# Gathers issued behind the squares, the values' product moved, next x rounded earlier in the turn

## The edit

On GpSimd the copy of the next gather's indices is made at the head of the turn, the squares come before the copy of the places, and the two gathers are issued behind the squares, ahead of the root mean square, instead of at the end of the turn. On TensorE the values' product stands behind the experts' second product, and the last hidden product is whole. On VectorE the bias of queries and keys comes between the two halves of the maxima, and the values and the next x are rounded ahead of the residual.

```diff
# GpSimd
+            def next_toks(t):
+                if not (isinstance(t, int) and t == 0):
+                    wait("xg_loaded", t * (16 * US))
+                nc.gpsimd.tensor_copy(toks[:, :], tok_of[:, bass.ds(t * US, US)]).then_inc(s["toks_ready"], 1)
+
+            def gather(t):
+                wait("toks_ready", t + 1)
                 for n in range(US):
                     nc.gpsimd.indirect_dma_start(
...
             def turn(i, base, ahead=2):
                 steps[0] = 0
+                if ahead >= 2:
+                    next_toks(i + 2)
+                keys_and_x(i)
+                if ahead >= 1:
+                    squares(i + 1)
                 next_places(i)
-                keys_and_x(i)
+                if ahead >= 2:
+                    wait("gT_ps", i + 2)
+                    gather(i + 2)
                 if ahead >= 1:
                     rms_norm(i + 1, base)
                 if ahead >= 2:
                     stage(i + 2)
                 expert_rows(i)
-                if ahead >= 2:
-                    wait("gT_ps", i + 2)
-                    gather(i + 2, base)
# VectorE
             def turn(e, i, last, ahead=2):
                 steps[0] = 0
+                merge_blocks(i)
+                if ahead >= 1:
+                    bias_qk(i + 1)
                 maxima(i)
-                if ahead >= 1:
-                    bias_qk(i + 1)
...
                 attention_rows(i)
                 if ahead >= 1:
+                    values(i + 1)
                     split(i + 1, 1)
                 attention_lo(i)
+                if ahead >= 2:
+                    hi_lo_x(i + 2)
                 residual(i)
                 if ahead >= 1:
                     keep_k(i + 1)
                     split(i + 1, 2)
-                    values(i + 1)
-                if ahead >= 2:
-                    hi_lo_x(i + 2)
# TensorE
                 scores(i, first)
-                pe.wait_ge(s["v_ready"], i + 1)
-                if ahead >= 1:
+                if ahead >= 1:
+                    pe.wait_ge(s["acc_done"], i + 1)
                     project_qk(i + 1)
                     transpose_rows(i + 1)
                 expert_pair(i, e)
+                if ahead >= 1:
+                    pe.wait_ge(s["qk_biased"], i + 2)
+                    project_v(i + 1)
                 transpose_exp(i, 0)
...
+                if ahead >= 1:
+                    pe.wait_ge(s["v_ready"], i + 2)
                 project_out(i)
                 if ahead >= 1:
-                    hidden(i + 1, 3, 0, HIDDEN * 3 // 4)
-                    pe.wait_ge(s["acc_done"], i + 2)
-                    project_v(i + 1)
-                    hidden(i + 1, 3, HIDDEN * 3 // 4, HIDDEN)
+                    hidden(i + 1, 3)
```

More of the change, by code:

```diff
@@ L200, in attention_and_experts @@
             gap_ready gap_exp wtop_ready xs_ready xT_ps xT_ready qk_ps qk_biased sq_ready ss_ready qw_ready
-            qkn_ready v_ps v_ready qkT_ps khalo_ready q_kept k_kept s_ps max_ready
+            qkn_ready v_ps v_ready qkT_ps khalo_ready q_kept k_kept s_ps merged max_ready
             exp_done pT_ps pT_low pT_high rlw_ready l_ps l_kept pv_ps at_ready aTh_ready aT_ready o_ps acc_done xres_loaded
             xres_ready xg_loaded gT_ps gTh_ready gT_ready h_ps h_evicted h_split y_ps y_evicted y_stored
-            y_free gathered0 gathered1 gathered2 gathered3 combined stored0 stored1 stored2
+            toks_ready y_free gathered0 gathered1 gathered2 gathered3 combined stored0 stored1 stored2
             stored3""".split()
@@ L391, in stage, with squares, rms_norm @@
                 nc.gpsimd.tensor_copy(xs[:, :], xn_all[:, bass.ds(t, 1), :]).then_inc(s["xs_ready"], 1)
-            def rms_norm(t, base):
+            def squares(t):
                 pool.wait_ge(s["qk_biased"], t + 1)
                 nc.gpsimd.tensor_tensor(sq, qkb[:, :], qkb[:, :], ALU.mult).then_inc(s["sq_ready"], 1)
+            def rms_norm(t, base):
                 wait("ss_ready", t + 1)
@@ L409, in _ @@
             stage(0)
-            def gather(t, base):
-                step(nc.gpsimd.tensor_copy(toks[:, :], tok_of[:, bass.ds(t * US, US)]), base)
-                pool.sem_inc(s["pool_held"], 1)
+            def next_toks(t):
[4 more added lines that the diff above has]
+                wait("toks_ready", t + 1)
                 for n in range(US):
@@ L423, in _ @@
             steps[0] = 0
-            gather(0, base0)
+            next_toks(0)
+            gather(0)
+            squares(0)
+            next_toks(1)
             rms_norm(0, base0)
             wait("gT_ps", 1)
-            gather(1, base0)
-            base0 += 4
+            gather(1)
+            base0 += 2
             def expert_rows(u):
@@ L457, in turn @@
                 expert_rows(i)
-                if ahead >= 2:
-                    wait("gT_ps", i + 2)
-                    gather(i + 2, base)
             turn(0, base0)
             with pool.Fori(1, NT - 2) as i:
-                turn(i, base0 + i * 3)
-            base0 += (NT - 2) * 3
+                turn(i, base0 + i * 2)
+            base0 += (NT - 2) * 2
             turn(NT - 2, base0, ahead=1)
@@ L796, in _, with merge_blocks, maxima @@
             base += steps[0]
-            PER = 1 + 1 + 1 + 1 + 1
-            def maxima(t):
+            PER = 1 + 1 + 1 + 1
+            blocks = S[:, :, :].rearrange("p j (u k) -> p (j u) k", k=P)
+            def merge_blocks(t):
                 dve.wait_ge(s["s_ps"], t + 1)
                 dve.sem_inc(s["dve_held"], 1)
[L801 to L805, removed]
+                V.copy_predicated(blocks[:, :, 0:WIN], later[:, :].bitcast(I32).unsqueeze(1).to_broadcast([P, NU, WIN]),
+                                  blocks[:, :, WIN:P]).then_inc(s["merged"], 1)
+            def maxima(t):
+                dve.wait_ge(s["merged"], t + 1)
+                V.tensor_reduce(nmax[:, :], blocks[:, :, 0:WIN], AX.X, ALU.max, negate=True).then_inc(s["max_ready"], 1)
             def expert_evicted(u):
@@ L855, in turn @@
                 steps[0] = 0
-                maxima(i)
+                merge_blocks(i)
                 if ahead >= 1:
                     bias_qk(i + 1)
+                maxima(i)
                 if last:
```

## What the kernel has to compute

```python
xn = _layernorm(x)
q, k, v = (heads(xn @ w + b) for w, b in ((wq, bq), (wk, bk), (wv, bv)))
q, k = _rmsnorm(q, qn_w), _rmsnorm(k, kn_w)
attn = softmax(where(invalid, -inf, q @ k.T / sqrt(D)))      # causal, 64 keys
a = attn @ v @ wo + bo
topk_vals, topk_idx = top_k(xn @ Wr.T, 2)
sort_idx = argsort(topk_idx.reshape(-1)); rev = sort_idx // 2
chunks = xn[rev].reshape(8, -1, 256)
eo = einsum(gelu(einsum(chunks, W1)), W2)
out = x + a + zeros.at[rev].add(eo * sw)
```

## Where the time went without the edit

| what | value |
|---|---|
| time, median of three runs | 1528.26 us |
| profiled execution | 1517.97 us |
| its span | 1516.2 us |
| TensorE busy | 1329.7 us (88%) |
| VectorE busy | 1156.1 us (76%) |
| ScalarE busy | 993.1 us (66%) |
| GpSimd busy | 988.1 us (65%) |
| GpSimd's power operation, one | 5458 ns, 64 of them |

### One profiled run, no edit

One profiled execution on the slowest core, in us unless ns is written; L12 is line 12 of the kernel. 1 busy time (PEld: TensorE's weight loads), 2 busy tenths in 40 slices (PEclk: granted clock), 3 DMA queues, 4 the chain that ended last, 5 costly groups with the idle time before them and its releaser, 6 DMA issues.

```text
span 1516.2 us, 42875 instructions
## 1 busy us (share of the span) xinstructions
PE 1329.7 (88%) x15407; PEld 1229.6 (81%) x15408; DVE 1156.1 (76%) x2075; ACT 993.1 (66%) x3191; POOL 988.1 (65%) x925
## 2 busy tenths in 40 slices
PE   6758999999999999899999999999999999999910
PEld 6637998899888998889889988888888989898900
DVE  7686777877778777777787777877687777777788
ACT  4546776777677776677676777667677767676610
POOL 6306777677777776777667776777766776677600
PEclk9868999999999999999999999999999999999965
DMA  9601001111110111101110002111111111111089
GB/s 299 216 17 47 29 31 56 63 35 35 62 53 27 35 35 62 55 28 31 62 62 31 29 30 86 35 35 35 55 52 35 35 62 48 32 35 35 29 307 365
DMA packets 68556, 102.66 MB, mean 68 GB/s; under 512 B 7592, under 2 KB 50096, under 8 KB 68528
## 3 DMA queue, kind: packets, MB, share of 16 engines
q1 hardware_dynamic: 47536, 60.33, 11.7%
q0 software_dynamic: 12288, 33.57, 7.0%
q10 hardware_dynamic: 8704, 8.39, 1.6%
HBM read 68.71 MB, written 33.55 MB: 67 GB/s over the span
## 4 chain that ended last, share of the span: by engine, by line
PE 34%; issue 26%; DVE 18%; DMA 11%; POOL 9%; POOLq 1%; DVEq 1%; SPq 1%; ACT 1%; ACTq 0%
PE ffn_ps L1083 12%; PE hidden_ps L1031 9%; DMA xy<-normed_rows,toks 7%; POOL expert_rows L434 4%; DMA out_dram<-raw 3%; DVE scores_ps L802 3%; PE scores_ps L1111 3%; DVE hl L728 2%; PE attn_ps L931 2%; PE scores_ps L1090 2%; POOL sq L396 2%; PE hidden_ps L1017 1%; DVE qkb L690 1%; DVE ss L694 1%; DVE scratch L755 1%
## 5 line engine op out<-in xcount | busy, mean ns | idle before, releaser
L399 POOL TENSOR_TENSOR rms<-rms,minus_half 128x32 f32<-128x32 f32 x64 | 349.3, 5458 | 5.3
L1031 PE MATMUL hidden_ps<-gTh,w1h 128*128 128x256 f32 x1024 | 309.3, 302 | 1.5 <-issue 1.5
L554 ACT ACTIVATE scratch<-scores_ps,nmax 128x64 f32<-128x64 f32 x1024 | 303.6, 355 | 8.9 <-DVE nmax L804 8.4
L1083 PE MATMUL ffn_ps<-w2h,hh 128*128 128x256 f32 x1024 | 294.8, 288 | 0.0
L1083 PE MATMUL ffn_ps<-w2h,hl 128*128 128x256 f32 x1024 | 288.9, 282 | 0.0
L1083 PE MATMUL ffn_ps<-w2l,hh 128*128 128x256 f32 x1024 | 288.8, 282 | 0.0
L1031 PE MATMUL hidden_ps<-gTl,w1h 128*128 128x256 f32 x1024 | 287.0, 280 | 0.0
L1031 PE MATMUL hidden_ps<-gTh,w1l 128*128 128x256 f32 x1024 | 286.5, 280 | 0.0
L530 ACT ACTIVATE hf<-hidden_ps 128x512 f32<-128x512 f32 x256 | 152.6, 596 | 170.7 <-PE hidden_ps L1031 163.6
L554 ACT ACTIVATION_READ_ACCUMULATOR scratch<-scores_ps,nmax 128x1 f32 x1024 | 254.6, 249 | 0.0
L1031 PEld LDWEIGHTS hidden_ps<-gTh,w1h 128*128 128x128 f32 x1024 | 193.7, 189 | 14.4 <-issue 14.4
(11 more groups left out here) (179 smaller groups left out, 3099.1 us busy)
## 6 DMA issues: line engine op xcount, KB each, us to landing
raw<-in_L_ffn_W_dram SPq DMA_DIRECT2D x32, 512.0 KB, 3.5
xn_all<-in_L_attn_x_dram SPq DMA_DIRECT2D x16, 512.0 KB, 8.8
normed_rows<-xn_all SPq DMA_DIRECT2D x16, 512.0 KB, 6.6
xres<-in_L_attn_x_dram SPq DMA_DIRECT2D x64, 128.0 KB
side<-expert_rows SPq DMA_DIRECT2D x16, 512.0 KB, 5.6
out_dram<-raw ACTq DMA_DIRECT2D x32, 256.0 KB, 6.0
hf<-expert_rows SPq DMA_DIRECT2D x8, 512.0 KB, 5.7
xy<-expert_rows SPq DMA_DIRECT2D x8, 512.0 KB, 5.8
```

What stands on the lines that cost most here:

```text
L399: step(nc.gpsimd.tensor_tensor(rms[:, :], rms[:, :], minus_half[:, :].to_broadcast([P, 2 * H]), ALU.pow), base)
L554: ex = nc.scalar.activation(e_sb[:, jj * DC + ag % DC, ag // DC, :], S[:, jj, ag * P:ag * P + WIN], ACT.Exp, bias=nmax[:, u:u + 1], accum_ ...
L1031: return MM(HB[:, q % 2, (f % 2) * UNIT:(f % 2 + 1) * UNIT], (w1h, w1l, w1h)[k][:, c, f * P:(f + 1) * P], (gTh, gTh, gTl)[k][:, c, :], sta ...
L1083: last = MM(FM[:, n * D:(n + 1) * D], h[:, c, rows], w[:, c, :], start=(c == 0 and k == 0), stop=(c == FCH - 1 and k == 2))
```

## Forecast, written ahead of the run

TensorE bounds the 64-turn loop; 58 us gained against 62 to 68 given back is 4 to 10 us slower, but gather waiting in the timed runs might go too: no change, 1526 us, 8 times in 10 between 1507 and 1544.

## Timing with the edit

Run time went up by 0.52%.

The changed kernel took 1532.14 us (median of 20 runs, 1526.01 to 1538.61), the kernel before 1524.53 us (20 runs): a ratio of 1.0052, 95% interval 1.0033 to 1.0071. It is slower by half a per cent; the forecast of 1526 us was a hair faster than the 1528.26 us known then.

The account below looks back on a forecast made before the run.

Parts of the forecast that it names:

- the two waits that would go: TensorE's waits for the gather (0.62 us a turn) and low half of x (0.31): 0.93 x 62 turns = 58 us gained.
- Its sum by the profile: 58 us gained against 62 to 68 us given back over the loop: 4 to 10 us slower.
- a guess: Timed runs lie some 10 us above the profiled one; any part of that spent waiting for gathers goes too.
- The new wait: TensorE's output projection waits for the attention rows' low half behind the values: 1.0 to 1.1 us a turn.
- Slower through late keys or x from GpSimd: Gathers ahead of GpSimd's power delay normalised keys beyond the new wait's cover: 0.3 us more a turn, 1545 us.
- Faster through an overlap of the values with ScalarE's rounding: VectorE's values overlap ScalarE's rounding of the attention rows: 0.3 us less a turn, 1507 us.

## Review

### Why the prediction was wrong

**The main cause.** The changed kernel is 7.6 us slower because three VectorE operations of the values were put between the attention rows and their low half, for which TensorE's output projection waits: 88.0 us in 63 turns of the loop, 90.2 us in all. With these operations taken off that way (the values read early into a buffer of their own by one addition, and put in place behind the third split), and all else of the change kept, this wait was 2.4 us in all and the kernel took 1443 us in a single run instead of 1532. VectorE ran its operations in their order: in one turn of the changed kernel ScalarE's high half was done at 730.69 us, and the low half started at 732.23, behind the values and a split. The Trainium skill says of VectorE, in "DVE: scalar operands, raw-bit mode, write accounting and state across instructions", section "5. Flops that outlive an instruction", that its queue is one in-order queue; the trace agrees.

**What was right.** The prediction named this wait, the two waits that would go, and TensorE as the engine that sets the loop's pace. Its sum by the profile, 4 to 10 us slower, comes near the measured 7.6 us and the 11.4 us by which the span grew, but by luck: two errors of opposite sign, told below, nearly cancel.

**The step that failed.** To that sum the prediction added a guess: the timed runs lay some 10 us above the profiled one, and if a part of that was waiting for gathers it would go too. This turned a sum that said slower into a forecast of 1526 us, no change. No row stood behind it, and the kernel was slower. Over 20 runs the kernel before took 1524.53 us instead of the 1528.26 us of the first three, so that some 4 of those 10 us were the spread of three runs. The median now lies 6.6 us above the profiled run before the change and 2.8 us after it; with one profiled run each, and timed runs from 1513 to 1534 us before, this doesn't show that waiting for gathers went from the timed runs.

**The new wait, taken at 1.0 to 1.1 us a turn, was 1.40** (88.0 us in 63 turns, where the sum had 62 to 68). Its price was read where the values ran before, 1.11 us. In the new place they take 1.31 or 1.32 us in most turns, and 1.36 in one turn read in full, where the low half came 1.47 us later than before. Most of the difference is the first copy, 0.51 us (median) instead of 0.29: in 48 of 63 turns it ended just behind the end of GpSimd's issue of a store. The split of 0.60 us that also stands there had been free; behind the values it became a part of the way. With the split moved behind the low half the kernel took 1489.6 us.

**The waits that would go, taken at 58 us, went nearly whole,** 35.4 us for the gather and 20.9 us, but for 0.8, for the low half of x. But the gain was not the sum of two edits. With GpSimd's order alone put back the kernel took 1537.0 us, at most some 5 us more: under the new wait the late gathers would have cost 6.1 us and not 35.4. The two terms of the sum were right as an account of waits, and wrong as prices of the single edits.

**What was left out** is the clock. Before the change eight waits of 1.9 to 3.1 us for a gather were followed by more than 3 us at half the clock (granted 0.50); in the changed kernel there were two such stretches. From 500 to 1400 us this gave, as an estimate, some 11 us back. It balanced a large part of the underrated wait, which is why the sum came out near the measurement.

**The ways out that the prediction named.** Slower through late keys or x from GpSimd did not happen: TensorE waited 5.3 us for GpSimd in the loop, 4.6 before. Faster through an overlap of the values with ScalarE's rounding did not come either: the split had filled this time before, and the rounding now ended 1.5 us ahead of the low half's start.

### What to carry to other kernels

Before an operation is moved up in an engine's order, list what stands behind it and is waited for: three operations that made TensorE wait 1.40 us a turn turned a gain of some 80 us (1448 us with the values back in their old place) into a loss of 8. Where only the release of a bank is urgent, read it with one operation in idle time and do the rest later: this took the changed kernel to 1443 us in a single run. Two waits that follow each other in a turn are not prices to be added; the first can cover the second, and only a run with one edit alone shows what that edit is worth.

### What the runs showed of the hardware that was not expected

A wait of 2.06 us in a stream of matmuls was followed by a granted clock of 0.50 for more than 3 us, and so were seven more of the 14 waits of 1.7 us and more before the change. After it, 63 waits of 1.40 us on average left the clock at 1.00 in all turns but two, and in these two another wait of 0.6 or 0.7 us had come shortly before. The Trainium skill's "TensorE: Matmul & The Clock Gate", section "What's actually happening", gives this clock two levels, 1.2 and 2.4 GHz; the windows here, 0.50 and 1.00 with mixtures at the edges, agree. Beside that, one copy of VectorE on 64 x 256 elements took 0.29 us in 56 of 63 turns before and a median of 0.51 us in its new place, with the same operands. GpSimd's timeline stands beside it in the turn shown:

```profile
729.65 1.10 POOL L441 DMA_INDIRECT expert_rows<-xy,places  x1 [0.19 <-issue]
```

This issue of a store ends at 730.75, and the copy, begun at 730.27, ends at 730.83. All 48 copies of 0.50 us or more ended 0.07 to 0.09 us behind the end of such an issue, which had begun 0.62 to 0.68 us ahead of them. With the values back in their old place, all else of the change kept, the copy took 0.29 us in all 63 turns. So the longer copies go with the end of GpSimd's issue. No run moved the stores alone, so that the cause is not shown.
